# Norms, o-projection, latents, experts and weight products of a two-layer kernel in one fp32r block

**Profile.** One profiled execution on the slowest core, in us unless ns is written; L12 is line 12 of the kernel. 1 busy time (PEld: TensorE's weight loads), 2 busy tenths in 40 slices (PEclk: granted clock), 3 DMA queues, 4 the chain that ended last, 5 costly groups with the idle time before them and its releaser, 6 DMA issues. The chain is left out here.

```text
span 2360.2 us, 32191 instructions
## 1 busy us (share of the span) xinstructions
PE 2042.4 (87%) x11528; PEld 1437.8 (61%) x11528; DVE 1423.6 (60%) x2599; ACT 1050.4 (45%) x2151; POOL 664.6 (28%) x554
## 2 busy tenths in 40 slices
PE   5897988988888996788995976899999999999998
PEld 3675766656655663333441645677777777777776
DVE  4743547766667534452112335888888888888875
ACT  3333555555555553210001214655555555555553
POOL 4534555455455441000000013222222222222210
PEclk9998999999899997898997798999999999999999
DMA  7866564353344323202307644121132123312211
GB/s 252 290 231 224 157 214 143 101 194 100 98 164 132 121 86 129 69 3 85 128 23 268 225 176 161 52 107 72 72 116 107 72 75 129 124 75 89 90 37 54
DMA packets 131309, 297.93 MB, mean 126 GB/s; under 512 B 19280, under 2 KB 65872, under 8 KB 124496
## 3 DMA queue, kind: packets, MB, share of 16 engines
q1 hardware_dynamic: 131152, 295.88, 36.2%
HBM read 221.66 MB, written 74.19 MB: 125 GB/s over the span
## 5 line engine op out<-in xcount | busy, mean ns | idle before, releaser
L1778 ACT ACTIVATE probs<-bank,nmax 128x512 f32<-128x512 f32 x256 | 176.6, 690 | 366.3 <-DVE nmax L1847 366.3
L1874 DVE TENSOR_TENSOR p_lo<-bank,p_hi 128x512 fp32r<-128x512 f32 x256 | 177.1, 692 | 163.0 <-ACT p_hi L1798 162.6
L1649 POOL TENSOR_TENSOR qk_lo<-roped,qk_hi 32x512 fp32r<-32x512 f32 x128 | 165.1, 1290 | 193.7 <-ACT qk_hi L1772 121.1
L1847 DVE TENSOR_REDUCE nmax<-bank 128x1 f32<-128x512 f32 x256 | 175.0, 684 | 9.6 <-PE bank L62 8.2
L1639 POOL TENSOR_TENSOR roped<-rot 128x512 f32<-128x512 f32 x32 | 41.2, 1287 | 458.5 <-DVE rot L1821 458.4
L1704 PE MATMUL bank<-id,probs 128*128 128x128 f32 x1024 | 155.5, 274 | 10.5 <-DVE probs L1854 10.4
L1854 DVE TENSOR_SCALAR probs<-probs,rsum 128x512 f32<-128x512 f32 x256 | 157.5, 615 | 9.1
L1161 DVE SCALAR_TENSOR_TENSOR pt<-bank,t_mask 128x256 f32<-128x256 f32 x256 | 91.9, 415 | 116.9 <-PE bank L953 115.6
L60 PE MATMUL bank<-xs,ffn_w 128*128 128x512 f32 x352 | 151.9, 431 | 10.2 <-issue 8.2
L1704 PEld LDWEIGHTS bank<-id,probs 128*128 128x128 f32 x1024 | 126.3, 140 | 51.1 <-DVE probs L1854 20.5
L1798 ACT ACTIVATE p_hi<-bank 128x512 fp32r<-128x512 f32 x256 | 151.2, 591 | 10.6 <-PE bank L1704 8.8
(11 more groups left out here) (256 smaller groups left out, 5032.0 us busy)
## 6 DMA issues: line engine op xcount, KB each, us to landing
ffn_w<-ffn_pieces SPq DMA_DIRECT2D x120, 512.0 KB, 3.7
uvo<-uvo_pieces SPq DMA_DIRECT2D x16, 2048.0 KB, 7.8
wq<-wq_pieces SPq DMA_DIRECT2D x16, 1536.0 KB, 7.0
ffn_pieces<-stage SPq DMA_DIRECT2D x30, 512.0 KB, 4.5
xs<-xn_pieces SPq DMA_DIRECT2D x4, 2048.0 KB, 8.2
gup<-in_gup SPq DMA_DIRECT2D x4, 2048.0 KB, 9.5
wk<-wk_pieces SPq DMA_DIRECT2D x16, 512.0 KB, 3.6
ffn_w<-ffn_pieces SPq DMA_DIRECT2D x16, 384.0 KB, 3.5
```

Source lines behind the costliest of these rows:

```text
L1649: nc.gpsimd.tensor_tensor(qk_lo[r, G % 2, kq, hh, :], roped[r, pair, :], qk_hi[r, G % 2, kq, hh, :].bitcast(F32), ALU.subtract).then_inc(r ...
L1778: nc.scalar.activation(probs[:, u % 3, :], banks[u % 3][:], ACT.Exp, bias=nmax[:, u % 4:u % 4 + 1], scale=1.0, accum_out=rsum[:, u % 4:u % ...
L1847: nc.vector.tensor_reduce(nmax[:, u % 4:u % 4 + 1], banks[u % 3][:], axis=X_AXIS, op=ALU.max, negate=True).then_inc(max_done, 1)
L1874: nc.vector.tensor_tensor(p_lo[:, H % 2, :, q], banks[3 + u % 2][:].rearrange("p (k q) -> p k q", k=NBLK), p_hi[:, H % 2, :, q].bitcast(F3 ...
```

**Starting point.**

| | before |
|---|---|
| median of 3 runs | 2363.4 us (2357.59 to 2369.14) |
| the profiled execution: time, span | 2361.96 us, 2360.2 us |
| PE, DVE, ACT, POOL busy, share of the span | 87%, 60%, 45%, 28% |
| mean granted TensorE clock | 0.951 |
| scan and layer 0 end, norms begin | about 905 us |
| attention issues its first loads | 1408 us |
| PE, idle and longest wait there, for `cq` from DRAM | 18.5 us |

**Task.**

```python
# layer 0: the scan's output is normed, scaled and projected
out = _ln(out, post_norm_weight, post_norm_bias)
x = x + out @ o_w.T + ffn(xn)
# layer 1
xn = _layernorm(x)
c_kv = xn @ W_DKV + b_DKV          # latents, 128 wide
c_q  = xn @ W_DQ + b_DQ            # latents, 384 wide
# q = c_q @ W_UQ + b_UQ, k = c_kv @ W_UK + b_UK, v = c_kv @ W_UV + b_UV, 16 heads,
# q[:64], k[:64] of a head through W_QR, W_KR and rope; ctx @ W_O + b_O
# experts: tokens taken in turn by 4 experts
gu = einsum('bgeh,ehd->bged', xn4, gate_up_proj)
out = einsum('bgei,eih->bgeh', silu(gate) * up, down_proj)
x = x + attn + out
```

**Patch.** The norms, the o-projection, the experts, the latents and the weight products become one block. The scan's output is transposed to tokens on partitions in 16 blocks of 128, its sum and its squares are taken along the free axis (a reduction on DVE, a Square with accumulation on ACT), it is scaled there, transposed back and split into two fp32r halves; the post norm's weight and bias go into the o-projection's weights and a column of constants. The second norm is done in the same way four steps behind the o-projection; the latents follow. All products of o-projection, latents and experts become three fp32r matmuls; the experts' weights are split on ACT and GpSimd in a ring of eight pieces. The weight products stay float32 and are made in four groups of eight pieces, each between the up products and the down products of an expert. The bias product with `W_O` becomes multiply-adds on DVE. Outside of it, only the identity tile is shared with attention instead of loaded again.

The loops that set the order, and the helpers that they call (stores, loads, semaphores and the blocks taken away are left out):

```diff
@@ -1210,326 +1119,565 @@
-        layer_norm("post", 1, for_tb(q_t), for_tb(q_t), affine=(SM["post_w"], SM["post_b"]), pe_wait=(load_ahead, lambda pe, t: None))
...
-        layer_norm("ln1", 0, for_tb(x1), lambda k, t: xn[:, k, t * TB:(t + 1) * TB].rearrange("p (e j) -> p e j", e=NEXP))
...
+            pieces = [(kind, m, t) for t in range(NTB) for kind, m in (("ckv", 0), ("cq", 0), ("cq", 1), ("cq", 2), ("tok", 0))]
+            NL = len(pieces)
+            for g in range(NHG):
+                pieces += [("uvo", HG * g + h, 0) for h in range(HG)] + [("wk", g, 0)] + [("wq", g, k) for k in range(NQ)]
+            PER_G = HG + 1 + NQ
+            NPCS = len(pieces)
...
+            FILL = {3: tuple(range(8))}
+            fills = lambda e, i: [NL + PER_G * e + x for x in FILL.get(i, ())]
+            ejobs = [(kind, e, i) for e in range(NEXP) for kind, i in
+                     [(kind, i) for i in range(NEI) for kind in ("gate", "up")] + [("down", o) for o in range(NF)]]
...
+            EARLY = 6
+            S0, SL, SE = -6, NO, NO + NL
+            block_at = lambda j, shift: j + shift if 0 <= j + shift < NB else None
+            ring_at = lambda j: j - (SE - 10) if 0 <= j - (SE - 10) < EARLY else None
+            tok_bank = lambda z, b: (banks[b % 2] if z else banks[(6, 7, 0, 1)[b]] if b < 4 else banks[6 + b % 2])
...
+                @block.gpsimd
+                def _(pool):
+                    for k in range(NF):
+                        pool.wait_ge(lwhi_done, k + 1)
+                        nc.gpsimd.tensor_tensor(lw[:, 1, k, :], lw_raw[:, k, :], lw[:, 0, k, :].bitcast(F32), ALU.subtract).then_inc(lwlo_done, 1)
+                    for r in range(NJE):
+                        pool.wait_ge(whi_done, r + 1)
+                        flat = ring[:, r % NRING].rearrange("p h k n -> p h (k n)")
+                        nc.gpsimd.tensor_tensor(flat[:, 1, :], e_raw[:, r % NRAWE, :], flat[:, 0, :].bitcast(F32), ALU.subtract).then_inc(wlo_done, 1)
 
...
+                    def to_tokens(z, b):
+                        t, c = b // NBLK, b % NBLK
+                        if z == 0 and b >= 4:
+                            pe.wait_ge(y_done[0], b - 3 if b < 6 else b - 1)
+                        if z == 1:
+                            pe.wait_ge(x1_done, NF * (t + 1))
+                            if b < 2:
+                                pe.wait_ge(y_done[0], b + 3)
+                            else:
+                                pe.wait_ge(y_done[1], b - 1)
+                        for k in range(NF):
+                            src = x1[:, k, blk(t)].rearrange("p (j e) -> p e j", e=NEXP)[:, c, :] if z else q_t[:, k, b * P:(b + 1) * P]
+                            ins = nc.tensor.transpose(tok_bank(z, b)[:, k * P:(k + 1) * P], src, ident[:])
+                        ins.then_inc(tok_ready[z], 1)
+
+                    def to_features(z, b):
+                        pe.wait_ge(y_done[z], b + 1)
+                        if b >= 1:
+                            pe.wait_ge(ylo_done[z], b)
+                        for k in range(NF):
+                            ins = nc.tensor.transpose(banks[3 - z][:, k * P:(k + 1) * P], y_tok[:, 2 * z + b % 2, k * P:(k + 1) * P], ident[:])
+                        ins.then_inc(feat_ready[z], 1)
+
...
+                    def o_proj(j, ks):
+                        t, o = j // NF, j % NF
+                        bank = banks[4 + j % 2]
+                        for k in ks:
+                            if k == 0:
+                                pe.wait_ge(ylo_done[0], NBLK * (t + 1))
+                                if j >= 2:
+                                    pe.wait_ge(x1_done, j - 1)
+                                if j == 1:
+                                    pe.wait_ge(c_done, 1)
+                            if j == 0:
+                                pe.wait_ge(owlo_done, k + 1)
+                            c = slice(o * P, (o + 1) * P)
+                            ins = exact_matmul(nc, bank[:], ow_hi[:, k, c], ow_lo[:, k, c], y_pc[:, t % 2, 0, k, :], y_pc[:, t % 2, 1, k, :],
+                                               start=(k == 0), stop=(k == NF - 1))
+                        if NF - 1 in ks:
+                            ins.then_inc(o_ready, 1)
+
+                    def piece(n):
+                        kind, m, t = pieces[n]
+                        bank = banks[6 + n % 2]
+                        if n < 2:
+                            pe.wait_ge(y_done[0], NB - 1 + n)
+                        else:
+                            pe.wait_ge(lo_done, upto(n - 2))
+                        if kind in ("ckv", "cq"):
+                            pe.wait_ge(lwlo_done, NF)
+                            pe.wait_ge(ylo_done[1], NBLK * (t + 1))
+                            c = slice(0, KVC) if kind == "ckv" else slice(KVC + m * P, KVC + (m + 1) * P)
+                            for k in range(NF):
+                                ins = exact_matmul(nc, bank[:], lw[:, 0, k, c], lw[:, 1, k, c], xn_hi[:, k, blk(t)], xn_lo[:, k, blk(t)],
+                                                   start=(k == 0), stop=(k == NF - 1))
+                        elif kind == "tok":
...
+                    def expert_job(r):
+                        kind, e, i = ejobs[r]
+                        n, q = NEI * e + i, NF * e + i
...
+                        for k in range(NF):
+                            if kind == "down":
+                                if i == 0:
+                                    pe.wait_ge(hlo_done, NEI * e + k + 1)
+                                xh, xl = hid_hi[:, k, :], hid_lo[:, k, :]
+                            else:
+                                xh, xl = of_expert(xn_hi[:, k, :], e), of_expert(xn_lo[:, k, :], e)
+                            ins = exact_matmul(nc, bank[:], ring[:, r % NRING, 0, k, :], ring[:, r % NRING, 1, k, :], xh, xl,
+                                               start=(k == 0), stop=(k == NF - 1))
+                        ins.then_inc(e_ready, 1)
+
+                    for j in range(S0, SE):
+                        if 0 <= j < NO:
+                            o_proj(j, (0, 1))
+                        b = block_at(j, 6)
+                        if b is not None:
+                            to_tokens(0, b)
+                        b = block_at(j, 4)
+                        if b is not None:
+                            to_features(0, b)
+                        if j == -3:
+                            out_bias()
+                        if 0 <= j < NO:
+                            o_proj(j, (2, 3))
+                        if SL <= j < SE:
+                            piece(j - SL)
+                        b = block_at(j, -4)
+                        if b is not None:
+                            to_tokens(1, b)
+                        b = block_at(j, -6)
+                        if b is not None:
+                            to_features(1, b)
+                    for r, (kind, e, i) in enumerate(ejobs):
+                        expert_job(r)
+                        if kind == "up":
+                            for n in fills(e, i):
+                                piece(n)
+                    biases()
 
...
+                    def spread(z, b):
+                        act.wait_ge(tok_ready[z], b + 1)
+                        act.wait_ge(nsum_done[z], b + 1)
+                        if b >= 2:
+                            act.wait_ge(feat_ready[z], b - 1)
+                        nc.scalar.activation(y_tok[:, 2 * z + b % 2, :], tok_bank(z, b)[:], ACT.Square, bias=nsum[:, z, b:b + 1], scale=float(HID),
+                                             accum_out=ssq[:, z, b:b + 1]).then_inc(ssq_done[z], 1)
+                        act.wait_ge(ssq_done[z], b + 1)
+                        if b == 0:
+                            act.wait_ge(cst_done, 2)
+                        nc.scalar.activation(dev[:, z, b:b + 1], ssq[:, z, b:b + 1], ACT.Sqrt, bias=eps[:, 1 - z:2 - z], scale=float(HID) ** -3)\
+                            .then_inc(dev_done[z], 1)
+
+                    def normalize(z, b):
+                        act.wait_ge(nmr_done[z], b + 1)
+                        nc.scalar.activation(y_tok[:, 2 * z + b % 2, :], tok_bank(z, b)[:], ACT.Identity, bias=nmr[:, z, b:b + 1],
+                                             scale=rec[:, z, b:b + 1]).then_inc(y_done[z], 1)
+
+                    def high(z, b):
+                        t, c = b // NBLK, slice(b % NBLK * P, (b % NBLK + 1) * P)
+                        act.wait_ge(feat_ready[z], b + 1)
+                        if z == 0:
+                            if t >= 2:
+                                act.wait_ge(o_ready, NF * (t - 1))
+                            dst = y_pc[:, t % 2, 0, :, c]
+                        else:
+                            if t == 3:
+                                act.wait_ge(o_ready, NO)
+                            dst = xn_hi[:, :, b * P:(b + 1) * P]
```

(192 more changed lines are left out.)

422 lines of the change are left out of this document (169 added, 253 removed).

**After the run.** New time over old: 0.9465, so faster.

The changed kernel takes 2237.99 us in the median of 4 runs (2234.52 to 2241.95), the kernel before 2366.01 us beside it: a ratio of 0.9465, 95% interval 0.9434 to 0.9496. That is 128 us less, where 93 were forecast, and inside the stated range.

The account below looks back on a forecast made before the run. TensorE was taken as longest engine in the old 503 us, waiting at seams; new norm steps hang on ACT and DVE. 45 + 94 + 73 + 196 = 408 us, about 95 saved: 2270 us, 2225 to 2320.

Parts of the forecast that it names:

- Cheaper products: In o-projection, latents and experts: three fp32r products at 0.69 us replace a float32 one at 0.88 us.
- Weight products: In the experts: eight pieces after each expert's up products, about 14 us each by the evacuations, 56 us.
- 8 of drain: In the experts: 8 us of drain, added to 132 us of products and 56 us of weight products, giving 196 us.
- The norm steps: In the o-projection: 12 steps with both norms, eleven ACT and DVE instructions in turn, 7.8 us each, 94 us.
- The latents' 20 steps: In the latents, where norm steps hang on ACT and DVE in turn: 73 us for 20 steps.
- the ten steps before: Ahead of the 12 steps where both norms run: ten steps, 45 us.
- The old stretch: From the scan's end, about 905 us, to the first attention work, about 1408 us: some 503 us in separate blocks.
- Transposes: Added in the new block: 256 transposes, four taking 0.45 us, about 29 us, off the path.
- The norms' gain: In the two old norms: about 65 us of TensorE sums with stalls, and two 13.4 us sets of reciprocals, removed.
- The other side: O-projection through experts: idle TensorE keeps its clock down, products cost 0.43 us, kernel ends at 2370 us; slower 0.04.

**Why the prediction was right, and where it was off.**

It forecast 2270 us, 93 us less; 2238 were measured, 128 us less. The main cause is the cheaper form of the products, three fp32r ones in place of a float32 one: with float32 products put back in the o-projection, the latents and the experts of the changed kernel 45 us were lost, and the old kernel with three fp32r products in these places gained 56. That is the largest share, and less than half.

Two placements were undone in the changed kernel. With the weight products and their loads behind all experts, and not between an expert's up and down products, it lost 31 us; with the second norm by itself, and not among the products of the o-projection and the latents, 27.5 us. These are differences of medians against 2237.99 us; by the ratios to the kernel before, which was timed beside each of them, the three losses are 51, 35 and 33 us (0.968, 0.9614 and 0.9604 against 0.9465). The last two are not shares of the 128 us, since what was put back is slower than what the old kernel had: weight products behind the experts take 90.1 us, where the old block took 75.0, and the second norm by itself takes 59.5 us, where the old one took 47.0.

- **Cheaper products: right.** The forecast took 0.88 us for a float32 product and 3 x 0.23 us for the exact one. With float32 put back in o-projection, latents and experts the changed kernel took 2283.45 us where 2299 follow from these prices (320 products of 0.19 us each), with it put back in the experts alone 2266.64. The other way round, the old kernel with three fp32r products in these places took 2306.47 us against 2362.4. The Trainium skill, "FP8 and Floating Point Precision", section "TensorE Precision Notes", says that a true float32 product makes four passes through the array; the trace agrees, 0.88 us against 0.23 for one fp32r product, 3.8 times as long, so that three are cheaper than one.

- **Weight products: right in size.** The forecast gave the experts with their weight products 196 us; they take 194.0. With the weight products taken out to behind them, the experts alone take 132.4 us, so that between them the weight products add 61.6 (56 and 8 of drain were forecast). In that run the kernel took 2269.34 us, and three waits for the next weights, 31.9 us in all, account for about all of its loss. One such insertion in the changed kernel, from the timeline of TensorE (start us, length us, what, and in brackets the idle time before it):

```profile
1164.26 1.88 PE L1361 MATMUL bank<-q_t 128*128 128x512 f32 x4
1167.25 2.39 PE L1361 MATMUL bank<-q_t 128*128 128x512 f32 x4 [1.11 <-DVE piece_lo L1597]
1169.86 1.10 PE L1367 MATMUL bank<-w_rot,q_t 128*128 128x64 f32 x8 [0.22 <-DVE piece_lo L1597]
...
1174.78 1.97 PE L1367 MATMUL bank<-w_rot,q_t 128*128 128x64 f32 x8 [0.61 <-DVE piece_lo L1602]
1176.51 0.77 PE L60 MATMUL bank<-lat_w,y_pieces 128*128 128x512 f32 x1
1177.08 0.63 PE L61 MATMUL bank<-lat_w,y_pieces 128*128 128x512 f32 x1
1177.50 0.63 PE L62 MATMUL bank<-lat_w,y_pieces 128*128 128x512 f32 x1
```

  It takes 12.3 us where 14 were forecast, and no load is waited for. The forecast had the evacuations set its length (ACT and DVE emptying the bank of a finished product); TensorE waits for them for 2.9 us here, and is busy with the weight products for 9.2. What was not forecast: behind it the clock is at half (0.50 from 1176.5 to 1180.0 us), and the down products start 0.43 us apart.

- **The norm steps: the term that was off.** The forecast had 12 steps of the o-projection in which both norms run, at 7.8 us each, 94 us. These lines are the start of the first and of the seventh of these steps on TensorE, and of the step behind the last (columns as above):

```profile
970.01 0.50 PE L60 MATMUL bank<-y_pieces,xn_hi 128*128 128x512 f32 x1 [1.37 <-DVE y_pieces L1583]
...
1004.62 0.49 PE L60 MATMUL bank<-y_pieces,xn_hi 128*128 128x512 f32 x1
...
1032.03 0.48 PE L60 MATMUL bank<-xn_hi,lat_w 128*128 128x512 f32 x1
```

  So the 12 steps take 62.0 us, 32 less. Two things were wrong in the term. Both norms run in full in only the first six of them: the first norm's last transposes to tokens start at 1001.6 us, in the sixth, and its last transposes back come in the eighth. And those six take 34.6 us, 5.8 each: the forecast strung eleven instructions of ACT and DVE on one chain, but they work on different token blocks and overlap, DVE busy for 19.3 of the 34.6 us and ACT for 22.2, TensorE for 29.1. The other six take 27.4 us, 4.6 each, TensorE busy for 24.0 of them. The latents' 20 steps were put at 73 us and took 61.7; the ten steps before took 27.4 + 18.1 = 45.5 against 45.

- **The old stretch: 14 us too long.** The forecast counted 503 us from 905 us on, but the scan's last work still ran there; the first norm's first product starts at 920.5 and the stretch is 489.1 us. So the forecast had the old stretch 14 us too long and the new one 45 (408 us against 363.2); the first error hides part of the second, and the 31 us left are the miss within 4 us.

- **Transposes: not off the path.** They were forecast at 29 us beside the path. In the last two steps of the o-projection TensorE waits for nothing (7.3 us busy from 1024.7 to 1032.0), and of the 3.68 us of a step its eight transposes take 0.83:

```profile
1027.52 0.63 PE L1304 MATMUL bank<-ident,k_t 128*128 128x128 f32 x4
1027.99 0.60 PE L1312 MATMUL bank<-ident,y_tok 128*128 128x128 f32 x4
1028.35 0.48 PE L60 MATMUL bank<-y_pieces,xn_hi 128*128 128x512 f32 x1
```

  All 256 would be 32 x 0.83 = 27 us at this rate, an estimate near the forecast's 29. There they are on the path; how many of the others are was not tried.

- **The norms' gain was put down to the wrong thing.** The forecast listed the old norms' sums on TensorE (65 us) and their wide reciprocals (27 us) as removed. With three quarters of those sums left out of the old kernel it gained 8 us (0.9966, 0.9954 to 0.9979), with a copy instead of the reciprocals about 7 (0.9972, 0.9951 to 0.9993). And with the second norm in the new form but alone, between o-projection and latents, it takes 59.5 us, longer than the old norm's 47.0 (at a granted clock of 0.55 against 0.87), while among the products it costs 30.0. What counts is that other work fills its waits; whether the old form would have gained as much among products was not tried.

- **The other side** (the clock stays down through the products, 2370 us) did not come: the granted clock is 0.95 in the o-projection, 0.94 in the latents and 0.93 in the experts. It is 0.50 in the six steps before the first product.

Open: how the other 72 to 83 us of the 128 divide was not isolated. In the traces the old first norm and the o-projection, 106.3 us, became 87.1 with the second norm out of the way, the second norm's 47.0 became 30.0, and two pieces of TensorE work went: the latents' second product (14.5 us of float32 products, now transposes of 2.4 us) and the bias product with `W_O` (13.9 us of the 75.0 of the old weight products, now on DVE). How far each counts was not tried.

**What to carry to other kernels.**

A norm is best judged by what runs while it waits: in a stretch of its own it goes through three engines in turn, taking work off one of them gave back little, and the form that was slower alone (59.5 against 47.0 us, at a lower clock) cost 30.0 among products. Before estimating a pipelined loop, write down for each step which of its parts have started and which have ended, and take the longest engine's work per step as the lower bound and the sum of a chain only where one block's result feeds the next. Loads that a stage waits for can be hidden by cutting the stage into groups between longer products, which here was worth 31 us against the same groups in a row, with TensorE's work unchanged.

**What the runs showed of the hardware.**

A norm stretch made of transposes alone ran at a granted clock of 0.55, near the lower of the two levels (1.2 GHz), for 59.5 us, TensorE busy for 29.6 of them; its transposes start to end took 0.42 us, against 0.27 to 0.28 among products, where the clock was 0.95. The Trainium skill, "TensorE: Matmul & The Clock Gate", section "Part 4: PE-mode transpose", says that transposes do not engage the full clock as other matmuls do. The run agrees as far as it goes, but TensorE was also idle for half of the stretch, so it does not tell one reason from the other. One more number speaks for the transposes as the reason: in the old first norm with three quarters of its sums left out, where TensorE ran float32 products for only 11.8 of 37.0 us, the clock was 0.64. The pauses lie otherwise there, so this does not settle it. The latents right behind ran at 0.96.

A copy of 128x512 float32 elements took 0.43 us on DVE where the reciprocal takes 3.35, and still bought the kernel about 7 of the 8 x 2.92 = 23 us that this makes over eight of them.
